# Graph attention on one core: a V ring of sixteen slots kept to the end of the collecting stage, and some of its work moved from VectorE to ScalarE, TensorE and GpSimd

**Trace summary.** One profiled execution on the slowest core, in us unless ns is written; L12 is line 12 of the kernel. 1 busy time (PEld: TensorE's weight loads), 2 busy tenths in 40 slices (PEclk: granted clock), 3 DMA queues, 4 the chain that ended last, 5 costly groups with the idle time before them and its releaser, 6 DMA issues. The chain is left out here.

```text
span 2666.5 us, 33160 instructions
## 1 busy us (share of the span) xinstructions
PE 2021.5 (76%) x7437; PEld 1505.4 (56%) x7438; DVE 1812.6 (68%) x2309; ACT 883.3 (33%) x2257; POOL 1404.3 (53%) x1407
## 2 busy tenths in 40 slices
PE   6788878886567777778688788884667666668997
PEld 4555555554355656667455555652455555447786
DVE  6567777777766666667477777777577767665635
ACT  2222222222343433333222222222345544444221
POOL 3155655566565555552555555656556455554451
PEclk8887888888688988889788987886788889889999
DMA  6677777677566666563677777776656466765231
GB/s 244 245 209 228 225 225 228 208 233 233 162 182 191 193 193 196 180 184 122 224 225 214 227 218 228 224 225 199 200 164 207 153 201 196 231 206 182 93 113 46
DMA packets 225524, 523.65 MB, mean 196 GB/s; under 512 B 39707, under 2 KB 81563, under 8 KB 225446
## 3 DMA queue, kind: packets, MB, share of 16 engines
q0 software_dynamic: 106624, 349.00, 44.0%
q1 hardware_dynamic: 115942, 168.54, 18.7%
q10 hardware_dynamic: 2880, 5.24, 0.6%
HBM read 446.94 MB, written 75.39 MB: 196 GB/s over the span
## 5 line engine op out<-in xcount | busy, mean ns | idle before, releaser
L1946 PE MATMUL coll_banks<-coll_ev,coll_hot 128*128 128x260 f32 x2656 | 733.2, 430 | 296.4 <-DVE all_work L2067 188.0
L850 POOL DMA_INDIRECT v_ring<-v_rows,coll_index x624 | 609.2, 976 | 476.8 <-DVE coll_ev L2053 268.9
L850 POOL DMA_INDIRECT all_work<-k_rows,all_work x664 | 632.1, 952 | 432.6 <-issue 244.2
L1946 PEld LDWEIGHTS coll_banks<-coll_ev,coll_hot 128*128 128x128 f32 x2656 | 552.1, 214 | 449.3 <-issue 317.2
L1061 PE MATMUL score_q_ps<-score_q,score_hot 128*128 x1328 | 443.3, 462 | 222.2 <-DVE all_work L1089 135.1
L1089 DVE TENSOR_TENSOR all_work<-score_q_ps,all_work 128x1024 f32<-128x1024 f32 x332 | 405.3, 1222 | 277.2 <-DMA coll_others<-other_segments 89.4
L2067 DVE TENSOR_TENSOR all_work<-all_work,coll_banks 128x520 f32 x354 | 245.2, 693 | 347.1 <-remote 222.0
L1061 PEld LDWEIGHTS score_q_ps<-score_q,score_hot 128*128 128x128 f32 x1328 | 279.0, 220 | 347.6 <-issue 294.4
L2053 DVE TENSOR_TENSOR coll_ev<-v_ring,coll_banks 128x1024 f32<-128x1024 f32 x328 | 397.7, 1213 | 3.3 <-DVE coll_banks L2039 1.2
L1094 DVE TENSOR_REDUCE graph_edge<-all_work 128x1024 f32 (+1 forms) x332 | 397.9, 1209 | 0.0
L1168 ACT ACTIVATE score_hot<-score_local,all_iota_col 128x512 fp32r<-128x512 uint8 x166 | 119.9, 723 | 753.0 <-DVE all_work L1089 403.6
(11 more groups left out here) (322 smaller groups left out, 2321.0 us busy)
## 6 DMA issues: line engine op xcount, KB each, us to landing
score_xt<-x_turned SPq DMA_DIRECT2D x42, 512.0 KB
x_turned<-coll_xt SPq DMA_DIRECT2D x40, 512.0 KB
all_work<-k_rows,all_work POOLq DMA_INDIRECT x664
score_local<-local_dst SPq DMA_DIRECT2D x166, 64.0 KB
x_turned<-keys_xt SPq DMA_DIRECT2D x20, 512.0 KB, 4.5
score_skip<-in_x SPq DMA_DIRECT2D x40, 256.0 KB
v_rows<-score_v_out SPq DMA_DIRECT2D x40, 256.0 KB
skip_rows<-score_skip SPq DMA_DIRECT2D x40, 256.0 KB
```

Of the source, the lines that this page charges most:

```text
L850: nc.gpsimd.indirect_dma_start(rows(turn, times, s)[:, t, :], None, table, at).then_inc(arrived(turn, times, s), 16)
L1946: last = nc.tensor.matmul(sums[sum_slots[u]][:, part, :], m, ev[:, s % EVS, t, part * AGG // 2:(part + 1) * AGG // 2], start=s == 0 or t = ...
```

**Starting point.**

| what | before |
| --- | --- |
| time, median of three (range) | 2668.41 us (2663.75 to 2673.57) |
| profiled execution: its time, its span | 2668.39 us, 2666.5 us |
| busy: PE, DVE, ACT, POOL | 76%, 68%, 33%, 53% |
| mean granted TensorE clock | 0.86 of full speed |
| DMA over the span | 196 GB/s |
| second layer's collecting, last sum (L1946) at | 2420 us |

**Computes.**

```python
for l in range(L):
    q, k, v = ((x @ W[l] + b[l]).reshape(N, H, D) for W, b in ((Wq, bq), (Wk, bk), (Wv, bv)))
    a = (q[dst] * k[src]).sum(-1) * scale
    amax = segment_max(a, dst, N)
    e = exp(a - amax[dst])
    alpha = e / (segment_sum(e, dst, N)[dst] + 1e-16)
    agg = segment_sum(alpha[:, :, None] * v[src], dst, N).reshape(N, C)
    x = agg + (x @ Ws[l] + bs[l]) + enc
x = layer_norm(x, ln_g, ln_b)
x = relu(x @ W1 + b1) @ W2 + b2 + x
x = layer_norm(x, ln_g, ln_b) + enc
```

**Change tried.** In layer two the ring keeps sixteen slots for all steps. Room for W1 comes from elsewhere: its raw matrix and its low part lie where the raw matrices and Q's matrix were. W1 is loaded after the four slots in Q's matrix have been used, its high part is made by ScalarE in the last full body of sixteen steps, and its low part by GpSimd after the last gather (before: loaded early, split at steps 64 to 79 by ScalarE and VectorE). The first four blocks of turned rows (2 MB) are loaded into slots 2 to 5 once the thirteenth step from the end has been read out, and W2 (2 MB) into slots 6 to 9 four steps later; before, they were loaded from half 16 of 21 on, into Q's matrix and into a tile of their own. Per block, the division of the sums becomes eight ScalarE scalings of 64 columns, and the low part becomes a TensorE product with the negated identity, added in PSUM, and a ScalarE copy; the rest of the block's work moves by a step or two. VectorE's and GpSimd's loops over this stage are unrolled.

```diff
@@ -1512,6 +1512,14 @@
     more = layer + 1 < LAYERS
     with ExitStack() as stack:
         ph = Phase(nc, stack, f"coll{layer}")
+        if not more:
+            with ExitStack() as early:
+                early.enter_context(nc.sbuf_tensor("mlp_slots_0_1", [P, 2, TPS, C], F32))
+                yt_first = [early.enter_context(nc.sbuf_tensor(f"mlp_yt_first_{part}", [P, KC, GN], F32R)) for part in ("hi", "lo")]
+                with ExitStack() as once:
+                    w2_raw = once.enter_context(nc.sbuf_tensor("mlp_w2_raw", [P, FC, C], F32))
+                w2_lo, w2_hi = (early.enter_context(nc.sbuf_tensor(f"mlp_w2_{part}", [P, FC, C], F32R)) for part in ("lo", "hi"))
+                w2 = [w2_hi, w2_lo]
         ph.sb("rows_room", [P, V_RING, TPS, C])
         rows = k.v_ring
...
@@ -1557,13 +1565,11 @@
             y_stats, mean_var, y_scale = ph.sb("y_stats", [P, 6]), ph.sb("mean_var", [P, 2]), ph.sb("y_scale", [P, 3])
             columns, b1 = ph.sb("columns", [P, 2, KC]), ph.sb("b1", [P, FC])
             z_small = [ph.sb(n, [P, 2, w]) for n, w in (("z_stats", 6), ("z_mean_var", 2), ("z_scale", 2))]
-            w2_raw = ph.sb("w2_raw", [P, FC, C])
-            w1_raw = w2_raw[:].rearrange("p f n -> p (f n)").rearrange("p (i n) -> p i n", n=HID)
+            w1, w1_raw = [ph.sb("w1_hi", [P, KC, HID], F32R), k.w1_lo], k.w1_raw
+            with ExitStack() as early:
+                mlp_z = early.enter_context(nc.sbuf_tensor("mlp_z", [P, ZS, C], F32))
             xt = ph.sb("xt", [P, 2, 2, KC, P], F32R)
             x, skip, n_rows = ph.sb("x", [P, C]), ph.sb("skip", [P, C]), ph.sb("n_rows", [P, C])
-            slots = lambda i: rows[:, 4 * i:4 * (i + 1)].rearrange("p s t n -> p (s t n)").bitcast(F32R)
-            w2, w1 = ([slots(2 * m + i).rearrange("p (c n) -> p c n", n=n) for i in range(2)] for m, n in ((0, C), (1, HID)))
-            yt_first = k.wq
...
-            return (n - HEAD) % (V_RING if more or n < SWITCH else HALF)
...
-        STEADY = BODY * (2 if more else -(-SWITCH // BODY))
-        UNROLLED = 1 if more else -(-(SWITCH + HALF) // (2 * V_RING))
+        STEADY = BODY * 2
...
                 if not more:
+                    for i in range(KC):
+                        pool.wait_ge(w_hi, i + 1)
+                        nc.gpsimd.tensor_tensor(w1[1][:, i], w1_raw[:, i], w1[0][:, i].bitcast(F32), ALU.subtract).then_inc(w_lo, 1)
...
-                    for i in range(KC):
-                        load_w1(i)
...
+                    sp.wait_ge(ev_dve, weighed_by(V_RING + HEAD - 1))
+                    for i in range(KC):
+                        load_w1(i)
...
-                    sp.wait_ge(w_lo, KC)
+                    sp.wait_ge(order_known, 1)
+                    for half in range(16, HALVES - 1):
+                        norms_in(half, half)
+                    sp.wait_ge(ev_dve, weighed_by(STEPS - 13))
+                    for i in range(GB):
+                        mlp.load_turned(sp, i)
+                    store_xt(HALVES - 1 - (READY + 2), 0)
+                    store_n(HALVES - 1 - (READY + 1))
+                    sp.wait_ge(ev_dve, weighed_by(STEPS - 9))
                     sp.dma_start(w2_raw[:], k.W2.rearrange("(c p) n -> p c n", p=P)).then_inc(w2_in, 16)
-                    sp.wait_ge(order_known, 1)
-                    sp.wait_ge(ev_dve, weighed_by(V_RING + HEAD - 1))
-                    for half in range(16, HALVES):
-                        norms_in(half, half)
-                        if half < 16 + GB:
-                            mlp.load_turned(sp, half - 16)
+                    load_skip(HALVES - 1 - (READY - 1))
...
+                def less_high_part(j, u):
+                    pe.wait_ge(hi_ready, j + 1)
+                    nc.tensor.matmul(xt_ps, minus_ident[:], flat_xt(u, 0), start=False, stop=True, skip_group_check=True).then_inc(less_high, 1)
...
-                        if turns[h] and s % HALF == (5 if more else 2):
+                        if turns[h] and s % HALF == (5 if more else 3):
                             turn(2 * it + h - READY - (not more))
+                        if not more and turns[h] and s % HALF == 7:
+                            less_high_part(2 * it + h - (READY + 1), (h + READY + 1) % 2)
...
-                        v.reciprocal(inv_ps, inv[:]).then_inc(x_steps, 1)
+                        v.reciprocal(inv_ps if more or isinstance(j, int) and j == BLOCKS - 1 else inv[:], inv[:]).then_inc(x_steps, 1)
...
-                        if not more and weights and h == 1 and at % 2 == 0:
-                            weight_low(at // 4, at // 2 % 2)
...
-                            if at in (2, 3):
...
-                            if not more and at in (4, 5):
-                                moments(j, at - 4)
-                            if not more and at == 7:
-                                inverse_root(j)
-                        if lows[h] and at == 7:
-                            low_part(2 * it + h - (READY + 1), (h + READY + 1) % 2)
+                            if not more and at == 4:
+                                assemble(j, own, 2)
+                            if not more and at in (5, 6):
+                                moments(j, at - 5)
+                        if roots[h] and at == 0:
+                            inverse_root(2 * it + h - (READY + 1))
...
-                    with dve.Fori(STEADY // BODY, LOOPS) as it:
+                    for it in range(2, LOOPS):
                         body(it, (True, True), False, BODY, (True, True))
...
+                def scaled(j, own, part):
+
+                    act.wait_ge(x_steps, 3 * j + 2)
+                    wait_from(act, n_ready, j)
+                    for h in range(part * HEADS // 2, (part + 1) * HEADS // 2):
+                        at = slice(h * D, (h + 1) * D)
+                        last = nc.scalar.activation(x[:, at], k.work[:, bass.ds(own * AGG, AGG)][:, at], ACT.Identity, scale=inv[:, h:h + 1])
+                    if part == 1:
+                        last.then_inc(x_steps, 1)
+
+                def low_part(j, u):
+                    act.wait_ge(less_high, j + 1)
+                    nc.scalar.activation(flat_xt(u, 1), xt_ps, ACT.Copy).then_inc(lo_ready, 1)
...
-                        if not more and highs[h] and at == 0:
+                        if not more and highs[h] and at == 1:
                             normalise(half - (READY + 1))
-                        if not more and highs[h] and at == 5:
+                        if lows[h] and at == 2:
+                            low_part(half - (READY + 2), h % 2)
+                        if roots[h] and at == 2:
+                            own = node_block(act, half - READY)
+                        if roots[h] and at in (2, 3):
+                            scaled(half - READY, own, at - 2)
+                        if not more and highs[h] and at == (5 if last else 6):
                             gain_and_shift(half - (READY + 1))
-                        if roots[h] and at == 6:
+                        if roots[h] and at == 7:
```

More of the change, by code:

```diff
@@ L854, in gather_rows @@
             gather_half(turns * times + turn, turn, times)
-    with pool.Fori(unrolled, halves // turns) as it:
-        for turn in range(turns):
-            gather_half(turns * it + turn, turn, it)
+    if unrolled < halves // turns:
+        with pool.Fori(unrolled, halves // turns) as it:
+            for turn in range(turns):
+                gather_half(turns * it + turn, turn, it)
     for turn in range(halves % turns):
@@ L1218, in last_stage @@
     half = KC * GN
-    yt = [[w[:].rearrange("p c n -> p (c n)").rearrange("p (c n) -> p c n", n=GN) for w in c.yt_first],
-          [w[:] for w in k.yt_second]]
+    yt = [[w[:] for w in c.yt_first], [w[:] for w in k.yt_second]]
     y = work[:, 2 * half:4 * half].rearrange("p (u i n) -> p u i n", u=2, i=GB)
@@ L1226, in last_stage @@
     h_hi, h_lo = k.h
-    z = c.xt[:].rearrange("p u a c n -> p (u a c n)").bitcast(F32).rearrange("p (i n) -> p i n", i=ZS)
+    z = c.z[:]
     z_stats, z_mean_var, z_scale = c.z_small
@@ L1533, in soften_collect @@
         local_now = ph.sb("local_now", [P, TILES])
-        minus_ident = ph.sb("minus_ident", [P, P])
+        minus_ident = ph.sb("minus_ident", [P, P], F32R)
         if not more:
@@ L1619, in soften_collect @@
             root_known, scale_known = ph.sem("root_known"), ph.sem("scale_known")
-            n_ready, n_stored, gained = ph.sem("n_ready"), ph.sem("n_stored"), ph.sem("gained")
+            n_ready, n_stored, gained, less_high = ph.sem("n_ready"), ph.sem("n_stored"), ph.sem("gained"), ph.sem("less_high")
             yt_in = [ph.sem("yt_in0"), ph.sem("yt_in1")]
@@ L1627, in soften_collect @@
         HEAD = 0 if more else 4
-        SWITCH = V_RING + HEAD + 3 * V_RING
         def in_head(n):
@@ L1636, in slot_of @@
                 return n
-            return (n - HEAD) % (V_RING if more or n < SWITCH else HALF)
```

(53 more changed lines are left out.)

**After the run.** New time over old: 1.0039, so close to no change.

The kernel takes 2681.62 us in the median of 42 runs (2662.05 to 2702.32), against 2671.80 us (2655.45 to 2692.02) in as many runs before; the ratio is 1.0039, 95% interval 1.0025 to 1.0054. That is slower by 0.4%, about 10 us. (A ratio and its interval are estimated from the single executions, so it need not be the quotient of the two medians.) The profiled execution took 2679.2 us, with a span of 2677.4 us.

A forecast was written before the change was run, and what follows sets the result against it. The prediction took waits at both ends of the second layer's collecting ring, not VectorE's own work, as the limit. Ring 12 us and VectorE 4 us less, ScalarE 3 us more: 2668 to 2655, shaded to 2654 us, between 2632 and 2676.

The forecast's parts named there:

- the deeper ring: Second layer's collecting: about 98 steps after the switch to eight slots, 0.25 us each, 25 us; half counted, 12 us less.
- VectorE's relief: VectorE loses two operations of 0.68 us per block and W1's four subtractions; not the limit, so 4 us less.
- idle time read as late rows: Second layer's collecting: VectorE's sums waited 60.7 us for late rows, GpSimd 57.6 us for a slot; depth absorbs part.
- the price of the slots: Second layer's collecting: 3.13 us a step with sixteen slots against 3.38 us with eight, taken as 0.25 us a step.
- a warning: First layer, sixteen slots throughout and equal traffic per block, takes 3.48 us a step, so depth alone doesn't abolish the waits.
- ScalarE's term: ScalarE takes eight small scalings and a copy, roughly 2.5 us a block, its copies gating TensorE; charged 3 us more.
- strongest way to the other side: Transfers, not the ring, set the pace, so depth gives nothing: about 2690 us; slower was given chance 0.17.
- ScalarE's longer chain: Part of the slower case: with the late W2, ScalarE's chain adds about 0.8 us a block in second-layer collecting.
- a late W2: Part of the slower case: W2 loaded late adds 6 us at the hand-over to the last stage.

The follow-up runs named there:

- the memory part alone: Kernel before with sixteen slots to the end, W1, W2 and first turned rows placed as in the change, loops unrolled, block work unmoved: 2672.81 us, ratio 0.9993.

**Why the prediction was wrong.**

The prediction was 2654 us, between 2632 and 2676, from 2668 before: 12 us less for the deeper ring, 4 less for VectorE's relief, 3 more for ScalarE's work. The kernel took 2681.62 us against 2671.80.

**The step that failed: idle time read as late rows.** The prediction took VectorE's 60.7 us of "remote" idle time for rows that come late, and GpSimd's wait for a slot for a ring that is too short, and gave the sixteen slots 12 us. The rows landed 3.6 us after their request and lay ready for 19 us with eight slots and 47 us with sixteen; VectorE was waiting for TensorE's sums. The idle time stands before the sums, which read no rows; before the weighing, which does, VectorE was idle 0.4 us in 200 us, in the trace that the prediction was made from. With the ring of sixteen, W1, W2 and the turned rows as in the change, and the block work left as it was, the kernel took 0.9993 of the time before (0.9972 to 1.0015), and the same idle time stood in its trace (111.5 us over the stage, 110.9 before). So the ring's term of 12 us was nothing that can be told. GpSimd waits for a slot because it is ahead of the rest. With only four steps of lead the kernel was 0.4% slower, and still rows were not late.

**The comparison that misled.** 3.13 us a step in 100 us with sixteen slots and 3.38 us in 250 us with eight was read as the price of the slots. After the change the same two stretches, both with sixteen, held the same 32 and 74 steps; with the ring and its transfers changed alone they held 31 and 76. Why the early stretch is a little faster was not looked for. The first layer, sixteen slots and 3.48 us a step, was in the prediction as a warning and was right.

**The main cause of the measured outcome: the block's work as it was rearranged, by its new places and by the division on ScalarE, and not the ring.** The block work moved alone, without any change to the ring, made the kernel slower by 0.29% (0.09 to 0.49); the whole change 0.39% (0.25 to 0.54). Two pieces of it cost. First, the later places of the block's operations among the eight steps (skip rows, moments, root, normalising, turning and gain each a step later): with all operations on their old engines the kernel was 0.23% slower (-0.02 to 0.47), and with the whole change but the division back on VectorE 0.27% (0.05 to 0.50), together about 0.25% (an estimate, 0.09 to 0.42). The stage took 554.0 and 545.1 us in their profiles, against 532 to 538 in four kernels with the old places, the division on VectorE and the full lead of the ring. Second, the division of the sums moved to ScalarE: alone, at the old places, it cost 0.62% (0.40 to 0.85). What it adds to the new places isn't shown: 0.29, 0.39 and 0.43% in three kernels with both, 0.23 and 0.27% in two without the division, and all these intervals overlap. The prediction's sum had no term for the places.

**ScalarE's term.** The prediction charged 3 us in all for 2.5 us of work a block. The work is not what the division costs: ScalarE was idle for half of the stage before. In the trace it carries out its operations in the program's order, and after the change it stands, in the middle of each block's steps, until VectorE has the divisor (67.0 us over the stage), with the columns that TensorE needs next behind it. TensorE's wait for these columns rose from 31.7 us to 83.9 us; in the block looked at, TensorE then took 3.81 us for eight matmuls instead of 1.99, at the lower of its two clocks, and VectorE waited a second time, 2.5 us. With the division back on VectorE this wait fell to 27.6 us and the second idle time was gone, but the kernel was still 0.27% slower. So in the change as it stands this chain is seen in the trace and not shown to be the loss.

**Named but not chosen.** The prediction's strongest way to the other side had "ScalarE's longer chain" at 0.8 us a block, 16 us, plus 6 us for a late W2. The block work did cost, about 10 us, though in good part by its places and not by the length of ScalarE's chain; its premise, that transfers set the pace, is not borne out, since the rows were early. W2 was in time, for the last stage grew by 1.4 us only.

**VectorE's relief.** The prediction gave 4 us for work that leaves VectorE. VectorE has 27 us less to do, and its idle time grew by more: 162.7 us of the stage before (533.5 less 370.85), 198.8 after (543.0 less 344.2). It was worth nothing that can be told; moving the low part off VectorE alone left the time at 0.9994.

**The low part.** The product on TensorE and the copy on ScalarE were suspected in the course of the study, since TensorE was busy 11 us longer after the change. One profile of each kernel could not decide that: taking the product away did not bring the time back (1.0043), and the product with its copy, at the old places, cost nothing that can be told (0.9994, 0.9970 to 1.0018).

**What stays open.** How the loss of the change is split between the places and the division; why later places lengthen the stage; why the division costs more at the old places (0.62%) than it seems to at the new ones, where it may be that the order was made for it; and what starts the stalls of 4 to 8 us, which every kernel here has.

**What to carry to other kernels.**

Before a deeper buffer is paid for, look at how long data lies ready before it is read: a producer that waits for a free slot and a consumer that is idle do not together show late data, and a "remote" release is not yet a DMA. Look at the idle time before the instruction that reads the data, and not before its neighbour. An engine with half its time idle is still no free place for work that waits for a neighbour's result in the middle of its queue; a move whose input is made some steps earlier (the low part) cost nothing here, where one that waits for a fresh result (the divisor) cost 0.6%. Shifting small operations by a step or two, each on its old engine, is a change with a price of its own. When several changes come together, time each alone, and also the whole without each: here the division cost most alone, and taking it out of the whole gave nothing back that could be told.

**What the runs showed of the hardware that I had not expected.**

In many of the stalls the sequencers themselves were slow. Register operations that mostly take 0.05 us took 0.70 us each, on ScalarE and in most of the longer spells on SyncE at the same time, for up to 9 us. In the source view of the scalings after, the least, median and longest of one:

```profile
L2312 ACTq FUSED_REGOPS  x152: 13/46/698, 1950.1 to 2423.8; - x152
```

How many such spells there are depends on how they are counted. Taking operations of ScalarE's and SyncE's sequencers of over 0.4 us, of kinds whose median is under 0.15 us, joined when less than 3 us apart and single ones left out, the second layer's stage had 13 before (59 us in all), 15 after (83 us) and 8 with the memory part alone (40 us). The first and the last of these take the same time within 0.3%, so the length of the spells alone doesn't set it. In the change's kernel all of them began while GpSimd was issuing gathers back to back, one in 1.25 us, and most ended within 3 us of the last of them; 14 of the 19 bursts of eight gathers or more had one. Other kernels show it more loosely (10 of 19 before, 6 of 17 with the memory part alone). Whether the bursts cause the spells or both follow from the same thing was not tried.
